# Strassen's seven products for all sixteen output pairs of the second hidden layer, and its first input sums moved into the last step of the first hidden layer

## The edit

All 16 pairs of the second layer are now computed with seven products. The weight sums of its first two pairs are formed in the first tile as well, so there are 32 steps instead of 30. The first two products of the layer's first step read blocks of `H` as each Gelu writes them. The sums `X4` and `X3` are formed for three quarters of their columns inside the last step of the first layer, between VectorE's updates of the result (3 + 3 operations); the last quarter of both, and all of `X1`, `X7` and `X6`, follow that step, 14 operations in all. The PSUM banks no longer shift by two from tile to tile.

```diff
 NSLAB = 88
 NRING = 4
 NUNIT = 5
-NPLAIN = 2
-UT = 32 + 16 * 7 + 4 * NPLAIN + (16 - NPLAIN) * 7 + 16
-STEPS = 16 + 16 - NPLAIN
+UT = 32 + 2 * 16 * 7 + 16
+STEPS = 32
 NX = 10
 MU = math.sqrt(0.5)
 SD = math.sqrt(0.25 * math.pi)
...
                     loaded(u0 + j)
 
                     if a + j >= 8:
-                        back, which = (a + j - 8) // 7, (a + j - 8) % 7
-                        no0 = step_no(t, layer, back if layer == 0 else back + NPLAIN)
+                        no0, which = STEPS * t + (a + j - 8) // 7, (a + j - 8) % 7
                         if which < 2:
                             tensor.wait_ge(m_cp, 2 * no0 + which + 1)
                         else:
                             tensor.wait_ge(quad, 8 * no0 + (4, 6, 5, 7, 8)[which - 2])
-                    elif layer == 1:
-                        tensor.wait_ge(gel_p, 2 * NPLAIN * t + (a + j) // 2 + 1)
                     elif (a + j) % 4 == 0:
                         tensor.wait_ge(s1_sil, 32 * (t + 1) + 31 + (a + j) // 4)
                     elif (a + j) % 4 == 2:
                         tensor.wait_ge(s1_mul, 32 * (t + 1) + 31 + (a + j) // 4)
                     for k in range(16):
-                        if c == 0 and j < 2:
+                        if c == 0 and layer == 1 and j < 2:
+                            tensor.wait_ge(gel_q, 4 * (STEPS * t + k) + 3 + j)
+                        elif c == 0 and layer == 1 and k == 0:
+                            tensor.wait_ge(x2_sum, 5 * t + j - 1)
+                        elif c == 0 and layer == 0 and j < 2:
                             tensor.wait_ge(s1_mul, 32 * (t + 1) + 2 * k + 1 + j)
-                        elif c == 0 and j == 2:
+                        elif c == 0 and layer == 0 and j == 2:
                             tensor.wait_ge(x_sum, 16 * t + k + 1)
-                        if layer == 1 and c == NPLAIN and j >= 2 and k == 0:
-                            tensor.wait_ge(x2_sum, 5 * t + j - 1)
                         ins = tensor.matmul(
-                            bank((first_bank(t) + a + j) % 8), unit[(u0 + j) % NUNIT][:, k * 128:(k + 1) * 128],
+                            bank((a + j) % 8), unit[(u0 + j) % NUNIT][:, k * 128:(k + 1) * 128],
                             right[j](k), start=(k == 0), stop=(k == 15))
                     ins.then_inc(u_done, 1)
 
...
                             at = wi * 1024 + kc * 128
                             for th in range(2):
                                 ins = tensor.matmul(
-                                    bank((first_bank(t) + 4 * (o % 2) + 2 * wi + th) % 8),
+                                    bank(4 * (o % 2) + 2 * wi + th),
                                     unit[u % NUNIT][:, at:at + 128], xn_at(kc, th),
                                     start=(kc == 0), stop=(kc == 7))
                     ins.then_inc(u_done, 1)
                 for c in range(16):
                     step(t, 0, c)
-
-                for o in range(2 * NPLAIN):
-                    if o == 0:
-                        tensor.wait_ge(m_cp, 2 * step_no(t, 0, 15) + 1)
-                    tensor.wait_ge(quad, 8 * step_no(t, 0, 15) + (0, 4, 6, 8)[o])
-                    for e in range(2):
-                        u = ub(t) + 144 + 2 * o + e
-                        loaded(u)
-                        for k in range(16):
-                            if o == 0:
-                                tensor.wait_ge(gel_q, 4 * (STEPS * t + k) + 3 + e)
-                            for th in range(2):
-                                at = (2 * k + e) * TOK + th * 512
-                                ins = tensor.matmul(
-                                    bank((first_bank(t) + 2 * o + th) % 8),
-                                    unit[u % NUNIT][:, k * 128:(k + 1) * 128], H[:, at:at + 512],
-                                    start=(k == 0 and e == 0), stop=(k == 15 and e == 1))
-                        ins.then_inc(u_done, 1)
-                for c in range(NPLAIN, 16):
+                for c in range(16):
                     step(t, 1, c)
 
                 for half in range(2):
...
                         scalar.wait_ge(o_mul, 16 * tk)
                     if o >= 2:
                         scalar.wait_ge(s1_mul, so - 1)
-                    scalar.activation(tsil[o % 2][:, :], PS[(first_bank(t) // 2 + 2 * o) % 4][:, :], AF.Silu,
+                    scalar.activation(tsil[o % 2][:, :], PS[2 * (o % 2)][:, :], AF.Silu,
                                       scale=scl[:, o:o + 1]).then_inc(s1_sil, 1)
                 scalar.wait_ge(s1_mul, 32 * (tk + 1))
-                for c in range(16):
-                    quarters(t, 0, c)
-                for o in range(2 * NPLAIN):
-                    scalar.wait_ge(u_done, ub(t) + 144 + 2 * o + 2)
-                    scalar.activation(P[:, o * TOK:(o + 1) * TOK], PS[(first_bank(t) // 2 + o) % 4][:, :], AF.Gelu,
-                                      scale=scl[:, 96 + o:97 + o]).then_inc(gel_p, 1)
-                for c in range(NPLAIN, 16):
-                    quarters(t, 1, c)
+                for layer in range(2):
+                    for c in range(16):
+                        quarters(t, layer, c)
                 out_silu(tk)
 
 
...
                 vector.tensor_tensor(X7[:, cols], b21[:, :], b22, ALU.add)
                 vector.tensor_tensor(X6[:, cols], b11, b12[:, :], ALU.add).then_inc(x_sum, 1)
 
+            def quarter(e, th, g):
+
+                return bass.AP(H, (8 * g + e) * TOK + th * 512, [[32 * TOK, 128], [2 * TOK, 4], [1, 512]])
+
+            def sums2(t, which, g):
+
+                x, p, q, op = ((X4, (1, 0), (0, 0), ALU.subtract), (X3, (0, 1), (1, 1), ALU.subtract),
+                               (X1, (0, 0), (1, 1), ALU.add), (X7, (1, 0), (1, 1), ALU.add),
+                               (X6, (0, 0), (0, 1), ALU.add))[which]
+                vector.wait_ge(gel_q, 4 * (STEPS * t + 4 * g + 4))
+                ins = vector.tensor_tensor(bass.AP(x, 2048 * g, [[16 * 512, 128], [512, 4], [1, 512]]),
+                                           quarter(*p, g), quarter(*q, g), op)
+                if g == 3:
+                    ins.then_inc(x2_sum, 1)
+
             def quarters(t, layer, c):
                 u0, no = u_step(t, layer, c), step_no(t, layer, c)
-                a = 7 * (c if layer == 0 else c - NPLAIN)
-                m4, m3, m1, m7, m6 = [bank((first_bank(t) + a + j) % 8) for j in range(2, 7)]
+                a = 7 * (16 * layer + c)
+                m4, m3, m1, m7, m6 = [bank((a + j) % 8) for j in range(2, 7)]
 
                 def free(k):
 
...
                 vector.wait_ge(m_cp, 2 * no + 1)
                 free(0)
                 vector.tensor_tensor(ct[0][:, :], ct[3][:, :], m4, ALU.add).then_inc(quad, 1)
+                if layer == 0 and c == 15:
+
+                    for g in range(3):
+                        sums2(t, 0, g)
                 vector.wait_ge(u_done, u0 + 4)
                 vector.wait_ge(m_cp, 2 * no + 2)
                 free(1)
...
                 vector.wait_ge(quad, 8 * no + 5)
                 vector.tensor_tensor(ct[3][:, :], ct[3][:, :], m3, ALU.add).then_inc(quad, 1)
+                if layer == 0 and c == 15:
+
+                    for g in range(3):
+                        sums2(t, 1, g)
                 vector.wait_ge(u_done, u0 + 6)
...
                 for c in range(16):
                     quarters(t, 0, c)
 
-                vector.wait_ge(u_done, ub(t) + 144)
-                for x, p, q, op in ((X4, (1, 0), (0, 0), ALU.subtract), (X3, (0, 1), (1, 1), ALU.subtract),
-                                    (X1, (0, 0), (1, 1), ALU.add), (X7, (1, 0), (1, 1), ALU.add),
-                                    (X6, (0, 0), (0, 1), ALU.add)):
+                sums2(t, 0, 3)
+                sums2(t, 1, 3)
+                vector.wait_ge(u_done, u_step(t, 1, 0))
+                for which in range(2, 5):
                     for g in range(4):
-                        vector.wait_ge(gel_q, 4 * (STEPS * t + 4 * g + 4))
-                        ins = vector.tensor_tensor(
-                            bass.AP(x, 2048 * g, [[16 * 512, 128], [512, 4], [1, 512]]),
-                            quarter(*p, g), quarter(*q, g), op)
-                    ins.then_inc(x2_sum, 1)
-                for c in range(NPLAIN, 16):
+                        sums2(t, which, g)
+                for c in range(16):
                     quarters(t, 1, c)
                 outputs(tk)
 
...
                     gpsimd.wait_ge(s1_mm, 4 * i + 4)
                 elif 16 <= i < 80:
                     gpsimd.wait_ge(h_mm, i - 15)
-                    at = ((i - 16) // 32, (i - 16) % 32 // 2)
-                    if at in MADE:
-                        k = MADE.index(at)
-                        gpsimd.wait_ge(cmb, 5 * k + 5)
-                        gpsimd.wait_ge(pl_st[k % 2], 32 * (k // 2 + 1))
+                    k = (i - 16) // 2
```

(28 more changed lines are left out.)

## The program it belongs to

```python
xn = layernorm(x)                                       # x: (8, 4096, 1024)
q, k = silu(xn @ wqk) * gamma[i] + beta[i]              # width 128
v = silu(xn @ wv)
s = where(j > i, 0, laplacian(q @ k.T / S + rel_pos_bias)) @ v
h = silu((xn @ w1.T) * w1_s) * ((xn @ w2.T) * w2_s)     # width 4096, weights -1, 0 or 1
h = gelu((h @ h1.T) * h1_s)                             # 4096 -> 4096, the first large layer
h = gelu((h @ h2.T) * h2_s)                             # 4096 -> 4096, the second large layer
g = silu((h @ w3.T) * w3_s)                             # 4096 -> 1024
out = x + s * g
```

## The kernel as it stood

| quantity | value |
| --- | --- |
| time, three runs | 5033.07, 5186.64 (median), 5506.38 us |
| the profiled execution | 5029.37 us, span 5027.8 us |
| TensorE busy | 4964.6 us, 99% of the span, granted clock 9 tenths or more in every slice |
| VectorE, ScalarE, GpSimd busy | 26%, 16%, 10% |
| chain that ended last | TensorE 97% |
| DMA | 733 MB moved, mean 146 GB/s |
| Gelu of one 128x512 quarter on ScalarE | 721 ns |
| weight units loaded by a tile | 266, of which 8 are plain weights of the second layer |

### One profiled run, no edit

One profiled execution on the slowest core, in us unless ns is written; L12 is line 12 of the kernel. 1 busy time (PEld: TensorE's weight loads), 2 busy tenths in 40 slices (PEclk: granted clock), 3 DMA queues, 4 the chain that ended last, 5 costly groups with the idle time before them and its releaser, 6 DMA issues.

```text
span 5027.8 us, 58584 instructions; the slowest of 8 cores (5022.8 to 5027.8 us)
## 1 busy us (share of the span) xinstructions
PE 4964.6 (99%) x23124; PEld 2255.6 (45%) x23124; DVE 1329.9 (26%) x2005; ACT 828.0 (16%) x1011; POOL 482.3 (10%) x911
## 2 busy tenths in 40 slices
PE   6899999999999999999999999999999999999999
PEld 3444444444444444444444444444444444444444
DVE  5541122111221332222221332223221432222222
ACT  4531110000000111111111111111110111111111
POOL 0000000000000001111111001111110001111110
PEclk9999999999999999999999999999999999999999
DMA  7323479987998544444448544444448544454447
GB/s 194 100 76 81 78 155 205 215 195 170 203 210 212 105 76 140 154 151 121 152 152 204 100 76 151 152 152 120 154 152 191 101 86 154 152 147 125 151 151 167
DMA packets 198345, 733.10 MB, mean 146 GB/s; under 512 B 22816, under 2 KB 29088, under 8 KB 186688
## 3 DMA queue, kind: packets, MB, share of 16 engines
q0 software_dynamic: 131984, 524.09, 44.1%
q1 hardware_dynamic: 65376, 205.27, 12.4%
q10 hardware_dynamic: 720, 0.00, 0.0%
HBM read 759.94 MB, written 153.36 MB: 182 GB/s over the span
## 4 chain that ended last, share of the span: by engine, by line
PE 97%; DVE 1%; issue 1%; ACT 1%; DMA 0%; DVEq 0%; SPq 0%; ACTq 0%; POOLq 0%
PE ps L594 43%; PE ps L530 18%; PE ps L615 13%; PE ps L664 6%; PE ps L486 5%; PE ps L508 4%; PE ps L635 3%; PE ps L550 2%; PE ps L420 1%; PE ps L463 1%; DVE bnst L841 0%; ACT xn L681 0%; PE ps L399 0%; DVE vtmp L885 0%; PE ps L386 0%
## 5 line engine op out<-in xcount | busy, mean ns | idle before, releaser
L594 PE MATMUL ps<-X,unit 128*128 128x512 bf16 x7200 | 1568.7, 379 | 0.0
L594 PEld LDWEIGHTS ps<-X,unit 128*128 128x128 bf16 x7200 | 704.5, 98 | 849.5
L615 PE MATMUL ps<-H,unit 128*128 128x512 bf16 x3072 | 663.7, 379 | 1.1 <-DMA unit<-wall 1.1
L1211 POOL DMA_DIRECT2D unit<-cmbd x630 | 332.4, 528 | 1946.8 <-PE ps L594 1726.1
L615 PEld LDWEIGHTS ps<-H,unit 128*128 128x128 bf16 x3072 | 300.5, 98 | 363.8 <-issue 1.5
L530 PE MATMUL ps<-hA,ring 128*128 128x512 bf16 x2048 | 442.2, 379 | 0.0
L530 PE MATMUL ps<-H,ring 128*128 128x512 bf16 x2048 | 442.2, 379 | 0.0
L810 ACT ACTIVATE H<-ct,scl_sb 128x512 bf16<-128x512 f32 x288 | 207.8, 721 | 1091.7 <-DVE ct L1105 439.5
L594 PE MATMUL ps<-P,unit 128*128 128x512 bf16 x1536 | 339.4, 379 | 0.0
L1091 DVE TENSOR_TENSOR ct<-ct,ps 128x512 f32<-128x512 f32 x90 | 61.9, 688 | 962.0 <-PE ps L594 962.0
L530 PEld LDWEIGHTS ps<-hA,ring 128*128 128x128 bf16 x2048 | 200.4, 98 | 241.6
(11 more groups left out here) (91 smaller groups left out, 3057.0 us busy)
## 6 DMA issues: line engine op xcount, KB each, us to landing
unit<-cmbd POOLq DMA_DIRECT2D x630, 512.0 KB, 3.5
ring<-wall POOLq DMA_DIRECT2D x88, 1024.0 KB, 12.7
unit<-wall POOLq DMA_DIRECT2D x168, 512.0 KB, 5.6
cmbd<-stg SPq DMA_DIRECT2D x150, 512.0 KB, 15.3
cmbd<-ring SPq DMA_DIRECT2D x60, 512.0 KB, 11.7
xt<-x SPq DMA_DIRECT2D x32, 512.0 KB, 10.0
sd<-sstg SPq DMA_DIRECT2D x32, 512.0 KB, 2.6
s_t<-sd SPq DMA_DIRECT2D x32, 512.0 KB, 10.7
```

The costliest lines, as they stand in the source:

```text
L594: ins = tensor.matmul(bank((first_bank(t) + a + j) % 8), unit[(u0 + j) % NUNIT][:, k * 128:(k + 1) * 128], right[j](k), start=(k == 0), st ...
L615: ins = tensor.matmul(bank((first_bank(t) + 4 * (o % 2) + 2 * wi + th) % 8), unit[u % NUNIT][:, at:at + 128], xn_at(kc, th), start=(kc == ...
L1211: gpsimd.dma_start(unit[u % NUNIT][:, :], src).then_inc(u_ld[u % NUNIT], 16)
```

## A guess before measuring

TensorE was taken to bound the kernel; the lowest time of 5033 us less a 19 us gain, with nothing for sums or first-tile loads, was given as 5013 us, range 5000 to 5175 us.

## Measured

New time over old: 0.9944, so faster.

| | kernel before | changed kernel |
| --- | --- | --- |
| median of 14 executions | 5066.48 us | 5179.77 us |
| range of the 14 | 5029.19 to 6067.92 us | 5008.23 to 6016.85 us |
| the lower group: executions, range, median | 6, 5029.2 to 5033.1, 5030.3 us | 7, 5008.2 to 5012.0, 5010.2 us |
| cores of the profiled execution | 5022.8 to 5027.8, median 5025.9 us | 5002.5 to 5007.0, median 5005.1 us |
| ratio, with its 95% interval | | 0.9944 (0.992 to 0.9969) |

The long executions on either side come from a lower granted clock on one die or both, which happens with any of these kernels, so the medians of 14 say nothing of the change, and the comparisons here use the lower groups and the spans of cores at a clock of 0.997 or more. Then the kernel is faster by 20.1 us (5030.3 less 5010.2) or, by the core spans, by 20.8 us: 0.40%.

A forecast was written before the change was run, and what follows sets the result against it.

The forecast's parts named there:

- What bounds the stretch: Whole kernel: TensorE busy for 99% of the span, heading 97% of the chain of waits, so only its own time counts.
- The size of the gain: Second large layer, last three tiles: direct pairs' 55.4 us become 49.0 us of Strassen products, gaining 6.4 us a tile, 19 us.
- The cover for the 20 sums: Boundary of the layers: VectorE's sums, 23 us, lose the direct pairs' cover, yet come in time, so TensorE should not wait.
- 3 to 4 us: Boundary of the layers: the slack by which TensorE was expected to avoid waiting for the last Gelus and VectorE's sums.
- The first tile: Two more steps of weight sums made and stored, DMA share from 0.68 to some 0.91: no effect expected.
- The way to the slower side: Late sums, 25 us in three tiles, plus 20 us of first-tile slab waits: about 5060 us; slower by over 2% 0.03.

## Afterwards

### Why the prediction came out nearly right, and which term was off

The main cause of the measured outcome: 96 matmuls fewer on an engine that is never idle there, at 0.2159 us each, 20.7 us. It was measured as 20.1 us between the lower groups of executions (5030.3 to 5010.2 us), and as 20.7 us between the mean core spans of later runs on one chip (5026.3 to 5005.6 us). With 96 matmuls put back in another place of the changed kernel, and all else kept, the mean core span was 5026.0 us: the whole gain was gone.

**What bounds the stretch: right.** The forecast had TensorE alone setting the time. ScalarE copies the first product of each Strassen step as soon as it is finished. These copies come 24.17 to 24.18 us apart from step to step before the change and after it, and after it also across the boundary of the layers.

**The size of the gain: the term that was mis-sized.** The prediction priced a Strassen matmul at 0.219 us against 0.216 us for a direct one, so that the 224 of two Strassen steps cost 49.0 us and the gain was 6.4 us in a tile, 19 us in all. Both cost 0.2159 us. The 224 take 2 x 24.17 = 48.3 us, the 256 direct ones took 55.3 us, and the gain is 6.9 us in a tile. TensorE's timeline at the second tile's direct pairs in the kernel before (L635) and at the Strassen step behind them shows the price of a direct one, 55.26 us from start to start for 256:

```profile
2291.60 55.42 PE L635 MATMUL ps<-H,unit 128*128 128x512 bf16 x256
2346.86 7.07 PE L594 MATMUL ps<-H,unit 128*128 128x512 bf16 x32
```

The error lay in dividing a group's busy time by its count, as the note on the profile before proposes too. A run of back-to-back matmuls is shown as busy until the last one's 379 ns are over. In the trace of the changed kernel 32 matmuls beginning at 2267.33 us are shown as 7.07 us long, but the next begin at 2274.24 us: 6.91 us later. The tail of 0.16 us is counted once for each run, though the next run covers it. Strassen's groups change their input after every 32 or 80 matmuls, and 0.16/32 = 0.005 us is the excess of the dearer groups. The direct pairs read one tile for all 256, and their excess is below 0.001 us.

The Trainium skill, Perfetto Trace Analysis, section Identifying the Most-Contended Engine, says that the busy share of matmuls is no good measure of how close a kernel is to its peak, because pipelined instructions look smaller in the trace. This trace agrees that busy time is not the price, but here the sign is the other: a run looks longer than the time it takes up, 7.07 us for 6.91 us. The Trainium skill, TensorE: Matmul & The Clock Gate, section Back-to-back issue gap, gives about 216 ns for 512 columns as the isolated gap and about 131 ns as the sustained spacing in a stream of loads and matmuls. Here every matmul has its own weight load, and the sustained spacing is 215.9 ns at a granted clock of 0.998 of the full 2.4 GHz: the measurement bears out the first figure and not the second.

**The cover for the 20 sums: right in what happens, with one gap misread.** These sums, five input matrices X4, X3, X1, X7 and X6 of four operations each, had been formed by VectorE while TensorE computed the direct pairs. The products that read them now start 7 us after the first layer's end. Before, they started 62 us after it (2353.8 less 2291.6 us); the prediction's 55 us is the start of the first Strassen step, whose first two products read no sum. The prediction had the last but one Gelu about 1 us after the last step's end, X6 ready at 18 us where 20.9 us is the limit, and no wait of TensorE. In the trace the two late Gelus end 0.9 and 1.7 us after the step's end (2291.67 us), the sums end 17.8 us after it, and there is no wait. The slimmest margins are 2.2 us at the first product's last matmul and 2.8 us at X6. The prediction's own figures give 2.3 us (3.3 less 1) and 2.9 us (20.9 less 18), so its summary of "3 to 4 us" was too wide. It also took the gaps between VectorE's updates to be about 2.5 us. The first of the two gaps that it filled was 2.8 us long in the kernel before, but the second was 1.0 us, so the second three sums delay the update before the last by 2.2 us, from a start at 2288.9 us to 2291.1 us. The Gelu behind it waited for that, TensorE did not.

The early sums matter. With all 20 placed after the step, TensorE waited for X1, X7 and X6 in each of the three tiles, and the kernel took 5020.0 us instead of 5010.2 us. So the move of six sums keeps about 10 of the 20 us.

**The first tile: right.** The prediction expected nothing of two more steps of weight sums at a DMA share of some 0.91. The share was 0.91, and the kernel before with only these two steps added took 5029.6 to 5029.9 us, no more than without them.

**The forecast time and range.** 5013 us was forecast for the likeliest case, 2.8 us above the group at 5010.2 us. Three amounts make this up. The forecast started from 5033 us, the highest time of the group of before and not its middle, 5030.3 us, though the execution profiled before had taken 5029.4 us: 2.7 us too much. The mis-sized gain, 19 us where 20.1 us was measured, adds 1.1 us. The last is a slip of sum, as 5033 less 19 is 5014, and by luck it took 1 us off. The upper end of 5175 us was drawn from how far the repeated runs of before lay above their lowest. The changed kernel's went to 6017 us, and the median of all 14, 5179.77 us, is just above the range, while the lower group lies inside it. The way to the slower side, late sums together with waits for slabs, did not come about in either half.

### What to carry to other kernels

Price matmuls by the distance of events that follow them, such as the copies of one product from step to step, and not by busy time over count when groups of different run length are compared. When saved work was also the cover for another engine's block of operations, lay that block's deadlines out one by one; here a lead of six operations, put into the gaps of the last step, made the difference between 10 and 20 us. Before pricing a load that is added to a stretch of a saturated engine, look whether the engine's own inputs stay ahead of it: here ten more sums and their stores took the DMA share of 54 us from 0.68 to 0.92, and the kernel before took no longer with them (5026.2 against 5026.3 us of mean core span).

### What the runs showed that was not expected

- Gains and losses are linear to a fine degree here: 16 matmuls added to a step of 112 lengthened it by 3.45 to 3.46 us, the price of 16 elsewhere, and what the changed order of loads and banks cost or gave is below about 1 us.
- A wait shown in the profile is shorter than what it costs. With all 20 sums placed after the step, the waits for X1, X7 and X6 are listed as 0.82, 0.93 and 0.93 us, but from start to start TensorE lost 0.98, 1.10 and 1.09 us, since the idle time is counted only from the end of the earlier run's 0.16 us tail. Over nine waits that is 8.0 us listed and 9.5 us lost.
- The two added steps of weight sums alone, in the kernel before, raised the moved data from 733 to 740 MB and the DMA share of their stretch by 0.24, from 0.68 to 0.92, and the core spans stayed within their scatter of 5 us.
